# Value sums, beta and query sums of two token groups from one 80-column product, spread to the heads by copies inside SBUF

### What does this kernel compute?

```python
q, k, v = ((x @ W).reshape(b, s, NH, D) for W in (Wq, Wk, Wv))
beta = sigmoid(x @ Wbeta + b_beta)               # one value per token and head
# for each token: h = h * beta_t + k_t * sum(v_t)  ;  o_t[k] = sum_j q_t[j] * h[j, k]
o = _delta_scan(q, k, v, beta).reshape(b, s, hid)
attn = layernorm(x + o @ Wo + b_o) * ln_g + ln_b
# around it
h = layernorm(x) * (1 + ca) + sa
x = x + ga * attn(h)
h = layernorm(x) * (1 + cb) + sb
x = x + gb * moe(h)      # 8 experts 128 -> 256 -> 128, all computed, weighted by a top-2 softmax
```

### What was edited?

For groups B and C, the three products against repeated weights become one product against an 80-column weight: value sums in rows 0 to 15, query sums in rows 32 to 47, betas in rows 64 to 79. ScalarE reads them out of ps1 with their biases, and three transfers per group copy each row to its head's 8 partitions, SBUF to SBUF. The transfer that loads w2 is issued after group B's copies. The key projection of B and C goes to ps0, and turning group C's first norm waits for group B's key-value product. The written order changes on every engine. On VectorE, which the diff below leaves out, group A's gate rows are made before its state is read, and the router and the expert sums of group A come earlier; the tensors and semaphores that are only declared are left out too.

```diff
-        def beta_bank(g):
-            return up_ps[:, 1] if g is A else ps1
-
-        def v_bank(g):
-            return up_ps[:, 2] if g is A else ps0
-
         def k_bank(g):
-            return down_ps[:, 1] if g is A else ps1
-
-        def q_bank(g):
-            return up_ps[:, 0] if g is A else ps0
+            return down_ps[:, 1] if g is A else ps0
...
-        head_sums = sb("head_sums", [P, 2, HEADS])
+        ROWS = 32
+        of_heads = {"v": slice(0, HEADS), "q": slice(ROWS, ROWS + HEADS), "beta": slice(2 * ROWS, 2 * ROWS + HEADS)}
+        VQ, NARROW = slice(0, ROWS + HEADS), slice(0, 2 * ROWS + HEADS)
+        narrow_w = sb("narrow_w", [P, 2 * ROWS + HEADS])
+        first_of_head = sb("first_of_head", [P, 2 * ROWS + HEADS])
+        minus_b_beta = sb("minus_b_beta", [P, 1])
+        narrow_bias = sb("narrow_bias", [P, 1])
...
+
+            def spread_heads(g, which, ready, dst):
+                sp.wait_ge(ready, g.k)
+                src = narrow_cm[of_heads[which], g.tok].rearrange("h (o n) -> h o n", o=1)
+                sp.dma_start(dst[:, g.tok], src.broadcast_to([HEADS, HEAD, g.n])).then_inc(spread[which], 16)
+
+            def spread_all(g):
+                spread_heads(g, "v", vq_done, vsum_cm)
+                spread_heads(g, "beta", beta_done, beta_cm)
+                spread_heads(g, "q", vq_done, q_cm)
+
+            spread_all(B)
             sp.dma_start(w2[:], w2T).then_inc(w2_loaded, 16)
+            spread_all(C)
...
+            nc.gpsimd.memset(narrow_w[:], 0.0).then_inc(narrow_zero, 1)
+            nc.gpsimd.memset(first_of_head[:], 0.0).then_inc(narrow_zero, 1)
+            pool.wait_ge(narrow_zero, 2)
+            nc.gpsimd.affine_select(out=first_of_head[:, of_heads["beta"]], in_=first_of_head[:, of_heads["beta"]],
+                                    compare_op=ALU.not_equal, fill=1.0, base=0, pattern=[[-HEAD, HEADS]],
+                                    channel_multiplier=1).then_inc(first_set, 1)
...
             rstd("1", A)
             rstd("1", B)
+            add_shift(A)
             rstd("z", A)
-            add_shift(A)
             rstd("1", C)
             rstd("2", A)
             split_w1(4)
+            add_shift(B)
             split_w1(5)
-            add_shift(B)
             split_w1(6)
+            rstd("z", B)
+            gate_w2(0)
+            gate_w2(1)
             split_w1(7)
-            gate_w2(0)
-            rstd("z", B)
+            gate_w2(2)
+            rstd("3", A)
+            rstd("2", B)
+            gate_w2(3)
             split_w1(0)
-            gate_w2(1)
-            rstd("2", B)
-            rstd("3", A)
-            gate_w2(2)
-            gate_w2(3)
+            add_shift(C)
+            gate_w2(4)
             split_w1(1)
-            gate_w2(4)
             split_w1(2)
+            rstd("z", C)
             split_w1(3)
-            add_shift(C)
-            rstd("z", C)
             gate_w2(5)
+            gate_w2(6)
             rstd("2", C)
             rstd("3", B)
-            gate_w2(6)
+            rstd("3", C)
             gate_w2(7)
...
@@ -490,22 +518,39 @@
                 nc.scalar.activation(h_cm[:, g.tok], n1_bank(g)[:, 0:g.n], ACT.Identity, scale=scales[:, 0:1],
                                      bias=shift_a[:]).then_inc(h_done, 1)
 
-            def vsum(g):
-                act.wait_ge(v_ps_done, nth(g))
+            def vsum_a():
+                act.wait_ge(v_ps_done, 1)
                 act.wait_ge(bias_part_done, 2)
-                nc.scalar.activation(vsum_cm[:, g.tok], v_bank(g)[:, 0:g.n], ACT.Identity,
+                nc.scalar.activation(vsum_cm[:, A.tok], up_ps[:, 2, 0:A.n], ACT.Identity,
                                      bias=minus_bias_part[:, OF_V:OF_V + 1]).then_inc(vsum_done, 1)
 
-            def beta_root(g):
-                act.wait_ge(beta_ps_done, nth(g))
+            def beta_root_a():
+                act.wait_ge(beta_ps_done, 1)
                 act.wait_ge(bias_part_done, 1)
-                nc.scalar.activation(beta_tanh[:, g.tok], beta_bank(g)[:, 0:g.n], ACT.Tanh, scale=0.5,
+                nc.scalar.activation(beta_tanh[:, A.tok], up_ps[:, 1, 0:A.n], ACT.Tanh, scale=0.5,
                                      bias=half_beta_shift[:]).then_inc(beta_tanh_done, 1)
 
-            def beta(g):
+            def beta_a():
+                act.wait_ge(beta_tanh_done, 1)
+                nc.scalar.activation(beta_cm[:, A.tok], beta_tanh[:, A.tok], ACT.Identity, scale=0.5, bias=half[:])\
+                    .then_inc(beta_a_done, 1)
+
+            def narrow_vq(g):
+                act.wait_ge(narrow_ps_done, g.k)
+                act.wait_ge(narrow_bias_done, 1)
+                nc.scalar.activation(narrow_cm[VQ, g.tok], ps1[VQ, 0:g.n], ACT.Identity, bias=narrow_bias[VQ])\
+                    .then_inc(vq_done, 1)
+
+            def narrow_beta_root(g):
+                act.wait_ge(narrow_ps_done, g.k)
+                act.wait_ge(narrow_bias_done, 1)
+                nc.scalar.activation(beta_tanh[of_heads["beta"], g.tok], ps1[of_heads["beta"], 0:g.n], ACT.Tanh,
+                                     scale=0.5, bias=narrow_bias[of_heads["beta"]]).then_inc(beta_tanh_done, 1)
+
+            def narrow_beta(g):
                 act.wait_ge(beta_tanh_done, nth(g))
-                nc.scalar.activation(beta_cm[:, g.tok], beta_tanh[:, g.tok], ACT.Identity, scale=0.5, bias=half[:])\
-                    .then_inc(beta_done, 1)
+                nc.scalar.activation(narrow_cm[of_heads["beta"], g.tok], beta_tanh[of_heads["beta"], g.tok],
+                                     ACT.Identity, scale=0.5, bias=half[of_heads["beta"]]).then_inc(beta_done, 1)
 
             def modulate_h2(g):
...
@@ -543,74 +588,74 @@
 
             repeat_beta()
             modulate_h(A)
-            beta_root(A)
-            vsum(A)
-            beta(A)
+            beta_root_a()
+            vsum_a()
+            beta_a()
             normalize("1", B)
             modulate_h(B)
             copy_rows()
-            beta_root(B)
-            vsum(B)
-            beta(B)
+            narrow_beta_root(B)
+            narrow_vq(B)
+            narrow_beta(B)
+            round_w1(0)
             normalize("1", C)
-            round_w1(0)
             modulate_h2(A)
-            round_w1(1)
+            modulate_h(C)
             gelu(A, 0, 0)
-            center_h2(A)
             gelu(A, 0, 1)
             round_h2(A)
             gelu(A, 1, 0)
+            center_h2(A)
+            round_w1(1)
             gelu(A, 1, 1)
             gelu(A, 2, 0)
-            modulate_h(C)
             round_w1(2)
             gelu(A, 2, 1)
             gelu(A, 3, 0)
-            vsum(C)
             gelu(A, 3, 1)
             gelu(A, 4, 0)
-            beta_root(C)
+            round_w1(3)
             gelu(A, 4, 1)
             gelu(A, 5, 0)
             gelu(A, 5, 1)
-            normalize("2", B)
+            narrow_vq(C)
             gelu(A, 6, 0)
-            beta(C)
+            narrow_beta_root(C)
+            narrow_beta(C)
             gelu(A, 6, 1)
             gelu(A, 7, 0)
-            round_w1(3)
+            normalize("2", B)
+            modulate_h2(B)
...
@@ -665,14 +710,20 @@
             def key_value(g):
 
                 dve.wait_ge(k_ps_done, nth(g))
-                dve.wait_ge(vsum_done, nth(g))
+                if g is A:
+                    dve.wait_ge(vsum_done, 1)
+                else:
+                    dve.wait_ge(spread["v"], 16 * g.k)
                 dve.wait_ge(bias_part_done, 2)
                 nc.vector.scalar_tensor_tensor(out=kv_cm[:, g.tok], in0=k_bank(g)[:, 0:g.n],
                                                scalar=minus_bias_part[:, OF_K:OF_K + 1], in1=vsum_cm[:, g.tok],
                                                op0=ALU.add, op1=ALU.mult).then_inc(kv_done, 1)
 
             def scan(g):
-                dve.wait_ge(beta_done, nth(g))
+                if g is A:
+                    dve.wait_ge(beta_a_done, 1)
+                else:
+                    dve.wait_ge(spread["beta"], 16 * g.k)
                 dve.wait_ge(kv_done, nth(g))
                 if g.k:
                     dve.wait_ge(scan_done, g.k)
@@ -682,11 +733,16 @@
 
             def read_state(g):
                 dve.wait_ge(scan_done, nth(g))
-                dve.wait_ge(q_ps_done, nth(g))
-                dve.wait_ge(bias_part_done, 3)
-                nc.vector.scalar_tensor_tensor(out=o_cm[:, g.tok], in0=q_bank(g)[:, 0:g.n],
-                                               scalar=minus_bias_part[:, OF_Q:OF_Q + 1], in1=state_cm[:, g.tok],
-                                               op0=ALU.add, op1=ALU.mult).then_inc(o_done, 1)
+                if g is A:
+                    dve.wait_ge(q_ps_done, 1)
+                    dve.wait_ge(bias_part_done, 3)
+                    ins = nc.vector.scalar_tensor_tensor(out=o_cm[:, g.tok], in0=up_ps[:, 0, 0:g.n],
```

(288 more changed lines are left out.)

15 lines of the change are left out of this document (7 added, 8 removed).

### What did one profiled run look like?

One profiled execution on the slowest core, in us unless ns is written; L12 is line 12 of the kernel. 1 busy time (PEld: TensorE's weight loads), 2 busy tenths in 40 slices (PEclk: granted clock), 3 DMA queues, 4 the chain that ended last, 5 costly groups with the idle time before them and its releaser, 6 DMA issues.

```text
span 83.0 us, 1825 instructions; the slowest of 8 cores (81.7 to 83.0 us)
## 1 busy us (share of the span) xinstructions
PE 77.3 (93%) x584; PEld 71.9 (87%) x584; DVE 54.6 (66%) x263; ACT 40.1 (48%) x93; POOL 27.1 (33%) x47
## 2 busy tenths in 40 slices
PE   4996999989998999899999999999999999999960
PEld 4995989747985898799999999999999999999950
DVE  0155798896099547999536165889695777657580
ACT  4303474796886999587897979910200000000000
POOL 5030122839986599990483004000000000000000
PEclk9999999999999999999999999999999999999999
DMA  0978997000000000000000000000020000200003
GB/s 14 155 139 227 381 375 292 16 0 0 0 0 0 0 12 0 0 4 0 0 0 0 0 12 0 0 0 0 0 71 0 0 0 0 95 0 12 0 1 94
DMA packets 2026, 3.94 MB, mean 47 GB/s; under 512 B 352, under 2 KB 1504, under 8 KB 1760
## 3 DMA queue, kind: packets, MB, share of 16 engines
q1 hardware_dynamic: 1872, 3.81, 15.8%
q10 hardware_dynamic: 144, 0.01, 0.1%
HBM read 3.29 MB, written 0.52 MB: 46 GB/s over the span
## 4 chain that ended last, share of the span: by engine, by line
PE 67%; DVE 11%; ACT 8%; DMA 7%; issue 3%; SPq 1%; DVEq 0%
PE down_ps L1263 32%; DMA attn_in<-in_attn 7%; PE up_ps L1250 7%; PE up_ps L1247 7%; PE up_ps L1248 6%; PE up_ps L1243 2%; PE ps L1096 2%; PE up_ps L1100 2%; DVE x_tm L844 2%; PE ps L1230 2%; DVE h_lo L715 2%; DVE x_tm L707 2%; ACT n_tm L482 2%; DVE bn_all L636 1%; ACT hidden_cm L541 1%
## 5 line engine op out<-in xcount | busy, mean ns | idle before, releaser
L1263 PEld LDWEIGHTS down_ps<-w_gated,hidden_cm 128*128 128x128 f32 x248 | 28.4, 192 | 0.3
L1263 PE MATMUL down_ps<-w_gated,hidden_cm 128*128 128x128 f32 x248 | 28.5, 275 | 0.0
L541 ACT ACTIVATE hidden_cm<-up_ps 128x384 f32<-128x384 f32 (+1 forms) x48 | 20.4, 455 | 8.7 <-PE up_ps L1250 7.2
L844 DVE SCALAR_TENSOR_TENSOR x_tm<-down_ps,comb_tm,x_tm 128x128 f32<-128x128 f32 x62 | 18.2, 345 | 6.9 <-PE down_ps L1263 6.8
L1247 PE MATMUL up_ps<-h_hi,w_hi 128*128 128x384 f32 (+1 forms) x40 | 14.6, 365 | 0.0
L1250 PE MATMUL up_ps<-h_lo,w_hi 128*128 128x384 f32 (+1 forms) x40 | 13.1, 328 | 0.3 <-DVE h_lo L715 0.3
L1248 PE MATMUL up_ps<-h_hi,w_lo 128*128 128x384 f32 (+1 forms) x40 | 13.0, 325 | 0.0
L383 POOL TENSOR_TENSOR r<-mv,minus_half 128x3 f32<-128x3 f32 (+1 forms) x6 | 4.8, 805 | 11.3 <-DVE mv L645 11.3
L1106 PE MATMUL down_ps<-warm 128*128 128x128 bf16 x80 | 7.2, 260 | 1.0 <-DVE warm L928 1.0
L1250 PEld LDWEIGHTS up_ps<-h_lo,w_hi 128*128 128x128 f32 x40 | 7.5, 188 | 0.6 <-DVE h_lo L715 0.6
L1247 PEld LDWEIGHTS up_ps<-h_hi,w_hi 128*128 128x128 f32 x40 | 7.5, 188 | 0.6 <-ACT hidden_cm L541 0.2
(11 more groups left out here) (138 smaller groups left out, 101.5 us busy)
## 6 DMA issues: line engine op xcount, KB each, us to landing
w<-in_w1T SPq DMA_DIRECT2D x1, 1024.0 KB, 9.0
w<-in_w2T SPq DMA_DIRECT2D x1, 1024.0 KB, 12.0
x_tm<-in_x SPq DMA_DIRECT2D x2, 192.0 KB, 6.4
attn_in<-in_attn SPq DMA_DIRECT2D x1, 264.0 KB, 5.9
wmod_sb<-in_wmod SPq DMA_DIRECT2D x1, 256.0 KB, 6.5
out<-x_tm SPq DMA_DIRECT2D x1, 192.0 KB, 1.9
out<-x_tm SPq DMA_DIRECT2D x3, 64.0 KB, 1.7
x_tm<-in_x SPq DMA_DIRECT2D x1, 128.0 KB, 3.1
```

Source lines behind the costliest of these rows:

```text
L541: nc.scalar.activation(hidden_of(g, e)[:, f], src, ACT.Gelu).then_inc(gelu_done, 1)
L844: ins = nc.vector.scalar_tensor_tensor(out=x2_tm[:, at], in0=down_bank(g, e, t), scalar=comb_tm[:, g.first_tile + t, e:e + 1], in1=x2_tm[: ...
L1263: ins = nc.tensor.matmul(down_bank(g, e, t), hidden_of(g, e)[:, f, tile(t)], w2_gated[:, e, f, :], start=f == 0, stop=f == 1)
```

### How fast was the old version?

| | before |
|---|---|
| median of three runs | 84.48 us |
| the profiled execution's own time | 84.8 us |
| its span, slowest core (81.7 to 83.0 over the cores) | 83.0 us |
| TensorE products busy | 77.3 us, 93% |
| TensorE weight loads busy | 71.9 us, 87% |
| VectorE busy | 54.6 us, 66% |
| ScalarE busy | 40.1 us, 48% |
| GpSimd busy | 27.1 us, 33% |

### What happened to the run time?

New time over old: 1.103, so slower.

The changed kernel takes 93.20 us (median of four runs, 93.08 to 93.35), the kernel before 84.53 us (84.34 to 84.61): 1.103 times as long, 95% interval 1.099 to 1.107. The forecast was 83.8 us, from 83.0 to 84.9.

A forecast was written before the change was run, and what follows sets the result against it. The prediction took TensorE as the limit from the first expert product at 19.68 us almost to the end. Its sum: 84.48 - 1.3 (projections) + 0.5 (fillers) + 0.1 (short waits) = 83.8 us, range 83.0 to 84.9.

The forecast's parts named there:

- TensorE is the limit from the first expert product on.: From 19.68 us almost to the end, TensorE's longest wait is 0.3 us; only work removed from its queue there shortens the kernel.
- strongest way to slower: Between 20 and 34 us, nearly full ScalarE and GpSimd deliver group B's second normalization late; two stalls of about a microsecond each, 85.4 us.
- Two projections of group C fewer, 1.3 us; 0.5 us back for nine more fillers.: On TensorE, group C's two removed projections save 0.65 us each; nine added fillers before the first expert product cost 0.5 us.
- The filler term: Between group A's second turn and the first expert product, 20 fillers instead of 11, 0.06 us each, 0.5 us for nine.
- group A's chain: VectorE's second normalization ends at 18.43 us, ScalarE's modulation at 19.53; these set the first expert product at 19.68.
- The copies land within 2 to 3 us, off the path.: Three copies per group for B and C land in 2 to 3 us, covered by group B's room and group A's expert products.

### Why was the prediction wrong?

**The main cause.** The measured 8.7 us (84.5 to 93.2) are above all a lower granted clock of TensorE. In every changed run of that comparison at least six of the eight cores, 14 of 16 pairs, had a mean clock of about 0.865; in the profiled run that was 1.00 up to 25 us and 0.81 from there to the end. Those cores took 90.0 to 91.6 us, the three of the same runs at full clock 82.4 to 83.3 us: about 8 us for the clock. The profiled execution of the kernel before ran at 1.00 on all cores. At full clock the change costs much less, 1.3 us where there are enough cores to average (83.7 against 82.4 us in a later comparison): waits for the copies of 2.0 us, less a gain of 0.7 us.

**"TensorE is the limit from the first expert product on."** Right of the kernel before, and it is why the clock costs so much: sixteen down products that took 1.95 us at 1.00 took 2.30 us at 0.81. The forecast counted products at the duration of before and had no term for the clock, neither in the sum, nor in the range, nor in its strongest way to slower (85.4 us by late normalizations). That is the step that failed. The way to slower that it did name, late second normalizations of group B, was small: TensorE waited 0.4 us for it in a run of the changed kernel with the w2 load issued ahead of the copies again.

**What draws the clock down.** Shown: the change does, and it is not the chip alone. Count a pair of neighbouring cores as low when one has a mean clock under 0.99. On a chip where half of the cores were low in every run of either kernel, the other four cores were low in 2 of 14 pairs with the kernel before and in 10 of 12 with the changed one. It is also not the change alone: on another chip the changed kernel had 1 low pair of 16 and took 86.4 us. Excluded as the single cause: TensorE's 1.25 us stop ahead of group A's second turn (filled, 11 of 12 pairs low), and, on the one chip where it was tried, the traffic of the copies (added to the kernel before, 84.74 us and 1 of 32 pairs). The load of w2, which the change issues behind group B's copies, is not needed for it: issued early again, 7 of 12 pairs were still low, and in the trace of that run four cores fell near 27 us all the same, the other four not before 50. Whether it has a part, and what in the new order has the rest, was not separated and stays open. The Trainium skill, "TensorE: Matmul & The Clock Gate", Part 1, describes a peak-current limit that sets a die to 13/16 of its clock once three of its cores run dense matmuls, and keeps it there while the load lasts. The level agrees with the 0.81 of this trace, and so does the hold in the first comparison; but here the clock was granted by pairs of cores and not by die, the kernel before, with TensorE busy for 93% of the span on eight cores, mostly ran at 1.00, and in the later runs the clock came back under load. The measurement decides.

**"Two projections of group C fewer, 1.3 us; 0.5 us back for nine more fillers."** The balance came out, but only where nobody waits for a copy, and partly by luck. With the w2 load early and the copies issued but not awaited (VectorE takes other data in their place), the kernel took 84.09 us against 84.71, 0.992 times (0.990 to 0.995); the forecast of 83.8 against 84.48 is 0.992 as well. The filler term was too large: twenty of them held the queue 1.12 us (18.98 to 20.10, one core), and the eleven of before, with the wait for ScalarE that they covered, 0.91 us (18.77 to 19.68), so they cost 0.2 us and not 0.5. Another term was missing: the forecast takes the time of the first expert product from group A's chain and leaves the chain as it was, but VectorE now makes the gate rows ahead of reading group A's state. From the end of group A's scan to the end of its second normalization it was 6.7 us before, 7.0 us in the changed kernel and 7.3 us with the copies not awaited (means of eight cores). In that last run the first expert product started 1.1 us later than before (20.23 against 19.12, means of eight cores, from two comparisons), of which about 0.3 us is the turn of group C's first normalization, moved ahead of it. From there the run saved about 1.5 us by these means (0.7 + 1.1 - 0.3, an estimate), more than the 1.3 us counted.

**"The copies land within 2 to 3 us, off the path."** Wrong. In the profiled run they landed 3.7, 4.4 and 4.6 us after issue. They were issued one behind the other, for group B 0.6 to 0.7 us apart, the beta copy only behind two ScalarE passes. Group B's key-value product, which the turn of group C's first norm now waits for, came late, so on one core with the w2 load early the first expert product started 0.4 us later than on the same core of another chip without the waits (20.82 against 20.43); group C's result came 1.2 us after TensorE was ready for it. Together 1.6 us on that core, and 83.7 against 81.7 us in the mean of the cores at full clock. This turns the 0.7 us gain into a 1.3 us loss and is 2% by itself: on a chip with full clock the changed kernel was 1.020 times as long (1.015 to 1.025). The Trainium skill, "DMA: Bandwidth & Descriptors", Rules for kernel authors, advises issuing a DMA early and waiting late so that its fixed cost overlaps with compute; the trace agrees, since the down products of four of group A's experts now stand ahead of the wait for group C, where one expert's stood before, and still fell 1.2 us short of covering it.

### What carries over to other kernels?

In a kernel that keeps TensorE full on all cores, the granted clock is a term of its own: look at it per core first, time a change on more than one chip, and compare cores at full clock before explaining a difference by the schedule. A copy inside SBUF between two engines took about 4 us from issue to landing here (3.7 to 4.6); it is worth the TensorE work that it saves (0.65 us a projection) only where each consumer has that much other work in front of it. And follow the chain of the first group through every engine's new order, even where the change is meant for the others: here one read moved behind some small VectorE work and cost about 0.3 us.

### What did the runs show of the hardware?

At a clock of 0.81 products did not become 1.23 times as long. Sixteen down products took 1.95 us at 1.00 and 2.30 us at 0.81, 1.18 times as long. In the timelines, up products of 384 columns follow one another every 0.17 to 0.18 us at 1.00 (core 7 of the changed kernel with the w2 load early, the first fence) and every 0.20 us at 0.81 (core 4 of the changed kernel, the second). From 38.18 to 43.30 us the latter made 26 steps, 0.197 us each, so about 1.13 times as long:

```profile
37.52 0.34 PE L1340 MATMUL up_ps<-h_hi,w_hi 128*128 128x384 f32 x1
37.70 0.34 PE L1341 MATMUL up_ps<-h_hi,w_lo 128*128 128x384 f32 x1
37.87 0.34 PE L1343 MATMUL up_ps<-h_lo,w_hi 128*128 128x384 f32 x1
```

```profile
38.18 0.37 PE L1340 MATMUL up_ps<-h_hi,w_hi 128*128 128x384 f32 x1
38.38 0.37 PE L1341 MATMUL up_ps<-h_hi,w_lo 128*128 128x384 f32 x1
```

And the same kernel took 93.2, 91.3 and 86.4 us on three occasions, the kernel before 84.5, 91.0 and 84.7: the level of the clock belongs to the chip as much as to the kernel.
